# Stream 1's routing inside the first expert tiles, and state outputs as four products

### What does this kernel compute?

```python
h = tok(x)                       # 2x2 convolution, then a full attention (144 x 144) per image
h = h + lru(layernorm(h))        # s[t] = L * s[t-1] + gamma * B x[t], complex; out = Re(C s)
h = h + ffn(layernorm(h))        # causal attention with rotary positions, then experts
...
# experts, of flat = rmsnorm(x):
probs = softmax(flat @ router_w.T)                   # 8 experts
tp, ti = top_k(probs, 2); tp = tp / (sum(tp) + 1e-9)
out = sum_e weights[:, e] * (silu(flat @ w1[e].T) * (flat @ w3[e].T)) @ w2[e].T
```

### What does the change do?

Two parts change what is computed where; the calls of all engines are put in a new order besides.

State outputs: `unrotated` on GpSimd, its buffer `ab` and its semaphore are gone. TensorE takes the four parts of `turned_back` as they are, with a negated copy of C's real part made once at the start.

Routing of stream 1: its first two steps and its exponential move into the loop, one step per tile from tile 2 on (before: the third step in tile 0). The exponential becomes a tanh of half the argument on ScalarE and three steps on VectorE, exp(x) = 2 / (1 - tanh(x / 2)) - 1. Four tiles, not two, are issued ahead of the loop on TensorE and ScalarE, before the weights of stream 0's first chunk; three gates on VectorE, where it was two, stand between the last steps of stream 0's routing.

```diff
@@ constants, once
+            link(V.tensor_scalar(cneg[:, :], wt[:, R_CRE, :], -1.0, None, ALU.mult))
@@ TensorE
                 def states_out(h):
                     st, a = h // 2, h % 2
-                    pe.wait_ge(s_rc.sem, s_rc.half(r, 2, h))
-                    mm(bank(h, 0), wt[:, R_CRE, :], part(ab[st][:, 0], a), start=True, stop=False)
-                    mm(bank(h, 0), wt[:, R_CIM, :], part(ab[st][:, 1], a), start=False, stop=True).then_inc(s_y.sem, 1)
+                    t = t4[st]
+                    pe.wait_ge(s_rb.sem, s_rb.half(r, 1, h))
+                    mm(bank(h, 0), wt[:, R_CRE, :], part(t[:, 0], a), start=True, stop=False)
+                    mm(bank(h, 0), cneg[:, :], part(t[:, 1], a), start=False, stop=False)
+                    pe.wait_ge(s_rb.sem, s_rb.half(r, 2, h))
+                    mm(bank(h, 0), wt[:, R_CIM, :], part(t[:, 2], a), start=False, stop=False)
+                    mm(bank(h, 0), wt[:, R_CIM, :], part(t[:, 3], a), start=False, stop=True).then_inc(s_y.sem, 1)
@@ GpSimd
-                def unrotated(h):
...
                 inputs_sum(0)
-                unrotated(0)
                 inputs_sum(1)
                 inputs_sum(2)
-                unrotated(1)
                 inputs_sum(3)
-                unrotated(2)
-                unrotated(3)
@@ ScalarE
                     act.wait_ge(s_tk[st].sem, s_tk[st].at(r, 2))
-                    A(re[st][:, :, :], rl[st][:, :, :], ACT.Exp).then_inc(s_re.sem, 1)
+                    if st:
+                        A(re[st][:, :, :], rl[st][:, :, :], ACT.Tanh, scale=0.5).then_inc(s_re.sem, 1)
+                    else:
+                        A(re[st][:, :, :], rl[st][:, :, :], ACT.Exp).then_inc(s_re.sem, 1)
...
                 root(3, 3, rstd)
+                silu(0)
+                silu(1)
+                silu(2)
+                silu(3)
                 weights_high(0, 0)
                 weights_out(0)
-                router_exp(1)
-
-                silu(0)
-                silu(1)
-                for n in range(2, N):
+
+                for n in range(4, N):
                     silu(n)
+                    if n == 6:
+                        router_exp(1)
...
@@ VectorE
+                def exponents(k):
+
+                    e = re[1][:, :, :]
+                    if k == 0:
+                        dve.wait_ge(s_re.sem, s_re.at(r, 1, 1))
+                        V.tensor_scalar(e, e, -0.5, 0.5, ALU.mult, ALU.add).then_inc(s_th.sem, 1)
+                    elif k == 1:
+                        dve.wait_ge(s_th.sem, s_th.at(r, 1))
+                        V.reciprocal(e, e).then_inc(s_th.sem, 1)
+                    else:
+                        dve.wait_ge(s_th.sem, s_th.at(r, 2))
+                        V.tensor_scalar(e, e, -1.0, None, ALU.add).then_inc(s_th.sem, 1)
...
                 route(0, 14)
+                gate(0)
                 route(0, 15)
+                gate(1)
                 route(0, 16)
                 route(0, 17)
-                scale(3, flat, 2)
-                scale(3, flat, 3)
+                gate(2)
                 weights_low(0, 0)
-                route(1, 0)
-                route(1, 1)
-
-                gate(0)
-                gate(1)
+
                 for n in range(N):
-                    if n >= 2:
+                    if n >= 3:
                         gate(n)
...
-                    if n < TOPK - 1:
-                        route(1, 2 + n)
+                    if 2 <= n < TOPK + 3:
+                        route(1, n - 2)
+                    if 10 <= n < 13:
+                        exponents(n - 10)
@@ TensorE, before the loop
                 first_products(0)
-                var(3, 2)
-                project2(1, 3)
+                var(3, 3)
                 first_products(1)
-                var(3, 3)
+                router(1)
+                first_products(2)
+                first_products(3)
                 weights_rows(0, 0)
-                router(1)
                 broadcast(0)

-                for n in range(2, N + BATCH):
+                for n in range(4, N + BATCH):
```

More of the change, by code:

```diff
@@ L725, in _ @@
                 attn1_exp(1, 2)
+                attn1_out(1, 1)
+                attn1_exp(1, 3)
                 attn1_exp(0, 6)
                 attn1_out(0, 4)
-                attn1_exp(1, 3)
-                attn1_out(1, 1)
+                attn1_exp(1, 4)
+                attn1_out(1, 2)
+                attn1_exp(0, 7)
                 attn1_out(0, 5)
-                attn1_exp(0, 7)
-                attn1_out(1, 2)
-                attn1_exp(1, 4)
+                attn1_exp(1, 5)
                 attn1_out(0, 6)
                 square(0, 0)
-                attn1_exp(1, 5)
                 attn1_out(1, 3)
@@ L744, in _ @@
                 attn1_exp(1, 7)
+                attn1_out(1, 5)
                 log(0, 0, 1, rstd, 0, 1.0)
-                attn1_out(1, 5)
                 square(0, 2)
+                root(0, 1, rstd)
                 attn1_out(1, 6)
-                root(0, 1, rstd)
                 log(0, 0, 2, rstd, 0, 1.0)
@@ L780, in _ @@
                 attn2_out(1, 0)
+                attn2_exp(1, 2)
                 attn2_exp(0, 5)
-                attn2_exp(1, 2)
                 attn2_out(0, 3)
+                attn2_exp(1, 3)
+                attn2_out(1, 1)
+                attn2_out(0, 4)
                 attn2_exp(0, 6)
-                attn2_out(0, 4)
-                attn2_out(1, 1)
-                attn2_exp(1, 3)
+                attn2_out(1, 2)
+                attn2_exp(1, 4)
                 attn2_out(0, 5)
                 attn2_exp(0, 7)
+                attn2_out(1, 3)
@@ L790, in _ @@
+                attn2_out(0, 6)
+                attn2_exp(1, 5)
                 attn2_exp(0, 8)
-                attn2_out(0, 6)
-                attn2_out(1, 2)
-                attn2_exp(1, 4)
+                attn2_exp(1, 6)
+                attn2_out(1, 4)
                 attn2_exp(0, 9)
-                attn2_exp(1, 5)
-                attn2_out(1, 3)
                 attn2_out(0, 7)
+                attn2_out(1, 5)
+                attn2_exp(1, 7)
+                attn2_out(0, 8)
+                attn2_out(1, 6)
@@ L813, in _ @@
+                attn2_out(0, 10)
+                attn2_out(1, 8)
                 attn2_exp(1, 10)
-                attn2_out(1, 8)
+                attn2_out(0, 11)
                 log(3, 3, 0, rstd, 1, 1.0)
+                attn2_out(1, 9)
+                root(3, 0, rstd)
+                attn2_exp(1, 11)
                 square(3, 1)
-                attn2_exp(1, 11)
-                attn2_out(1, 9)
+                attn2_out(1, 10)
+                square(3, 2)
                 log(3, 3, 1, rstd, 1, 1.0)
-                root(3, 0, rstd)
@@ L821, in _ @@
                 root(3, 1, rstd)
-                attn2_out(1, 10)
+                attn2_out(1, 11)
+                log(3, 3, 2, rstd, 1, 1.0)
                 inputs_high(0, 0)
-                square(3, 2)
-                attn2_out(1, 11)
+                router_exp(0)
                 inputs_high(0, 1)
-                router_exp(0)
+                root(3, 2, rstd)
                 inputs_high(0, 2)
-                log(3, 3, 2, rstd, 1, 1.0)
-                root(3, 2, rstd)
                 square(3, 3)
@@ L833, in _ @@
                 root(3, 3, rstd)
+                silu(0)
+                silu(1)
+                silu(2)
+                silu(3)
                 weights_high(0, 0)
                 weights_out(0)
-                router_exp(1)
-                silu(0)
-                silu(1)
-                for n in range(2, N):
+                for n in range(4, N):
                     silu(n)
-                    if n < 2 + CH and r + 1 < ROUNDS:
-                        tap0(r + 1, n - 2)
+                    if n == 6:
+                        router_exp(1)
+                    if n < 4 + CH and r + 1 < ROUNDS:
+                        tap0(r + 1, n - 4)
                     for q in range(CHUNKS):
@@ L1159, in _ @@
                 attn1_weights(0, 2)
-                attn1_weights(1, 0)
+                attn1_max(1, 1)
                 attn1_max(0, 4)
                 attn1_weights(0, 3)
-                attn1_max(1, 1)
+                attn1_weights(1, 0)
                 attn1_max(0, 5)
                 attn1_close(0, 0)
+                attn1_weights(1, 1)
+                attn1_weights(0, 4)
+                attn1_max(0, 6)
                 attn1_max(1, 2)
-                attn1_weights(0, 4)
-                attn1_weights(1, 1)
-                attn1_max(0, 6)
                 attn1_weights(0, 5)
@@ L1172, in _ @@
                 attn1_max(0, 7)
+                attn1_weights(1, 2)
                 attn1_close(0, 1)
-                attn1_weights(1, 2)
                 attn1_max(1, 4)
+                attn1_weights(1, 3)
                 attn1_weights(0, 6)
-                attn1_weights(1, 3)
```

(200 more changed lines are left out.)

97 lines of the change are left out of this document (43 added, 54 removed).

### Where does the old version spend its time?

One profiled execution on the slowest core, in us unless ns is written; L12 is line 12 of the kernel. 1 busy time (PEld: TensorE's weight loads), 2 busy tenths in 40 slices (PEclk: granted clock), 3 DMA queues, 4 the chain that ended last, 5 costly groups with the idle time before them and its releaser, 6 DMA issues. The chain is left out here.

```text
span 921.1 us, 15930 instructions
## 1 busy us (share of the span) xinstructions
PE 823.7 (89%) x5278; PEld 588.0 (64%) x5278; DVE 768.4 (83%) x1728; ACT 516.2 (56%) x1630; POOL 220.3 (24%) x257
## 2 busy tenths in 40 slices
PE   1988998899997899799999699979999879988997
PEld 1655565777764655677776455668776555557785
DVE  7688887899879788799978888889996888878986
ACT  5644784644483587544457367654446536854443
POOL 8135201223105500122201530022320352012222
PEclk9998998899998999799999999989999899998999
DMA  5000000000100000000010000000000000000000
GB/s 197 2 1 1 1 1 1 1 1 14 26 15 1 1 1 1 1 1 1 15 39 2 0 1 1 1 1 1 15 1 14 2 0 1 1 1 1 1 15 14
DMA packets 11601, 9.09 MB, mean 10 GB/s; under 512 B 9856, under 2 KB 10112, under 8 KB 11520
## 3 DMA queue, kind: packets, MB, share of 16 engines
q1 hardware_dynamic: 11520, 8.08, 3.2%
HBM read 5.72 MB, written 2.36 MB: 9 GB/s over the span
## 5 line engine op out<-in xcount | busy, mean ns | idle before, releaser
L706 ACT ACTIVATE sg<-PS 128x384 f32<-128x384 f32 x264 | 129.1, 491 | 167.1 <-PE PS L1622 163.8
L1139 DVE TENSOR_TENSOR tg<-sg,PS 128x384 f32<-128x384 f32 x264 | 143.3, 548 | 23.9 <-ACT sg L706 20.0
L528 POOL TENSOR_TENSOR km<-tg,km 128x384 f32<-128x384 f32 x88 | 88.9, 1011 | 265.4 <-DVE tg L1139 265.4
L1148 DVE TENSOR_TENSOR km<-tg,km 128x384 f32<-128x384 f32 x176 | 120.9, 687 | 5.9
L1621 PE MATMUL PS<-xs,w1h 128*128 128x384 f32 x264 | 103.2, 391 | 11.4 <-ACT sg L706 10.2
L658 ACT ACTIVATE t<-PS,ex 128x128 f32<-128x128 f32 x256 | 91.4, 392 | 31.0 <-DVE ex L1019 25.5
L1636 PE MATMUL PS<-km,w2t 128*64 128x192 f32 x1056 | 105.3, 335 | 0.2 <-DVE km L1148 0.2
L1625 PE MATMUL PS<-xs,w3h 128*128 128x384 f32 x264 | 94.5, 358 | 1.6 <-DVE tg L1139 1.6
L1622 PE MATMUL PS<-xs,w1l 128*128 128x384 f32 x264 | 91.0, 345 | 0.0
L1626 PE MATMUL PS<-xs,w3l 128*128 128x384 f32 x264 | 90.7, 344 | 0.0
L1636 PEld LDWEIGHTS PS<-km,w2t 128*64 128x64 f32 x1056 | 68.0, 136 | 28.5 <-issue 21.0
(11 more groups left out here) (200 smaller groups left out, 1810.6 us busy)
## 6 DMA issues: line engine op xcount, KB each, us to landing
img<-in_x_dram SPq DMA_DIRECT2D x8, 288.0 KB, 3.8
out_dram<-ot SPq DMA_DIRECT2D x16, 144.0 KB, 2.5
km<-in_up_dram SPq DMA_DIRECT2D x2, 704.0 KB, 8.8
wt<-in_small_dram SPq DMA_DIRECT2D x1, 704.0 KB, 7.4
cst<-in_consts_dram SPq DMA_DIRECT2D x1, 544.0 KB, 5.4
w2t<-in_down_dram SPq DMA_DIRECT2D x1, 352.0 KB, 9.4
km<-in_small_dram SPq DMA_DIRECT2D x1, 192.0 KB, 6.0
km<-in_experts_dram SPq DMA_DIRECT2D x1, 64.0 KB, 7.1
```

What stands on the lines that cost most here:

```text
L528: nc.gpsimd.tensor_tensor(hh[:, n % HH], tg[:, n % 3], wbs[:, c % 2], ALU.mult).then_inc(s_hp.sem, 1)
L706: A(sg[:, n % 2], PS[:, n % 2, 0:CW], ACT.Silu).then_inc(s_sg.sem, 1)
L1139: V.tensor_tensor(tg[:, n % 3], sg[:, n % 2], PS[:, 2 + n % 2, 0:CW], ALU.mult).then_inc(s_tg.sem, 1)
L1148: V.tensor_tensor(hh[:, n % HH], tg[:, n % 3], wbs[:, c % 2], ALU.mult).then_inc(s_hd.sem, 1)
```

### What were the times without the change?

| what | before |
|---|---|
| time, median of 3 runs | 922.4 us (919.69 to 925.18) |
| the profiled execution's own time | 923.02 us |
| its span | 921.1 us |
| busy: TensorE (PE) | 823.7 us, 89% |
| busy: TensorE's weight loads (PEld) | 588.0 us, 64% |
| busy: VectorE (DVE) | 768.4 us, 83% |
| busy: ScalarE (ACT) | 516.2 us, 56% |
| busy: GpSimd (POOL) | 220.3 us, 24% |

### What was predicted before the run?

TensorE was taken as the bound inside the tiles, the handover as idle time it could fill; in the state outputs VectorE soon limits. 922.4 - 16 - 4 = about 902, said as 904 us, 8 times in 10 between 892 and 917.

### Did it help?

New time over old: 0.9954, so close to no change.

| what | before | after |
|---|---|---|
| time, median of 20 runs each | 920.64 us | 916.17 us |
| ratio, 95% interval | | 0.9954 (0.9941 to 0.9966) |
| the profiled execution's own time | 923.02 us | 917.72 us |
| its span | 921.1 us | 915.4 us |
| busy: TensorE / VectorE / GpSimd | 823.7 / 768.4 / 220.3 us | 835.6 / 752.2 / 186.7 us |

The account below looks back on a forecast made before the run.

Parts of the forecast that it names:

- The handover: From second attention to expert tiles: silus 0 to 3 about 4.9 us sooner, two further tiles ahead; 4 us per round, 16 in all.
- the 3.7 of three tiles: In the handover: at most three gated tiles can be held before the weights arrive, three times 81/66, or 3.7 us.
- The state outputs: GpSimd's two operations leave the chain, added products cost TensorE 13 us, VectorE soon limits: about 1 us per round, 4 in all.
- The new order of the attentions: Both attentions, their calls reordered: counted as nothing.
- The stall inside the tiles: TensorE stalls 2 us for stream 1's weights near tile 20; with other losses, 930 us; slower by over 0.5%: chance 0.06.

### Why was the prediction wrong?

The direction was right, the size was not: 904 us was forecast from 922.4, the measured pair is 920.64 and 916.17 us. The step that failed is the largest term of the sum, 4 us per round from the handover between the second attention and the expert tiles; it gave 0.15.

**The handover (forecast: 4 us per round; measured: 0.15).** The forecast said that silus 0 to 3 would follow the last root directly, 4.9 us sooner, and that three tiles could be held gated, so that the tile loop would end 4 us sooner. The silus came, and even sooner: the first one starts 6.5 us behind stream 0's first router step, where it was 14.6. But what releases the loop is the first tile that can be weighed and so give its buffer back, and that needs the expert weights. The change did not bring them sooner. They were ready 14.79 us behind the first router step, 1.7 us later than the 13.08 of before. Tiles held ahead of them gave 1.9 us back, not the 3.7 of three tiles, from 82.18 to 80.32 us from the weights to the last silu, and the two cancel. With the old handover put back into the changed kernel the weights were ready after 12.29 us and the time was 917.4 us, against 916.17: the new handover brought the weights 2.5 us later and gave nothing that can be told from noise.

**Main cause: the two extra tiles were put in front of the weights' own transposes, on a TensorE at half clock.** The weight rows were ready on VectorE at 378.71 us in round 1, and TensorE took them at 380.77, 2.06 us later, behind tiles 2 and 3. Two gates ahead of the last router steps on VectorE cost some 0.8 us more (from the first router step to the rows 9.38 us, 8.59 with the gates behind). Moving the weights in front of tiles 2 and 3 and the gates behind the router steps, with the same silus, same routing and same tiles, took the kernel to 902.8 us, 13.4 us below the changed one, and gave the missing 4 us per round in handover and tiles (95.26 us before the change, 91.38). Part of that gain went through the clock, whose half-clock stretch fell from 13.7 to 6.8 us. Between two kernels that kept the full clock there, the order is worth 1.5 us per round (91.90 and 90.37 us). Three lists were moved at once; the share of each was not measured by a run of its own.

**The half clock, which the forecast did not price, is the other half of that cause.** TensorE's granted clock was at 0.5 for 13.7 us in each handover of rounds 1 to 3, from 377.2 to 390.8 us in round 1; before the change it was 6.8 to 10.2 us. Ahead of the fall TensorE had been busy for 2.44 us of the 5 from 372 to 377 us, waiting for the last of stream 0's inputs (1.27 us) and for stream 1's last normalisation (0.45 and 0.84 us); before the change it was busy for 4.57 us of the same 5, and its clock fell at 379.1 us, in a later pause. The early tiles, which were to fill idle time, ran in this stretch: a matmul of 384 columns took 0.52 us in place of 0.33, the first six second products 2.19 in place of 1.20. With nine unused products per round in the idle spots, and the order of the weights as in the change, the clock never fell in the handover and the kernel took 908.7 us. A kernel with the changed handover and GpSimd's join put back had 4.6 us of half clock there on the mean and took 93.3 us for handover and tiles, against 95.11. By the Trainium skill, "TensorE: Matmul & The Clock Gate", Part 1, the gate follows how busy the engine has been and throttled is its default state; the traces of this handover agree, with half clock behind the thin stretch and full clock with the unused products in it. One fall elsewhere does not look like this, and what set it stays open: in the kernel with the weights first and unused products, the clock fell at 486.7 us with TensorE busy for 4.62 of the 5 us before. The two costs overlap: removed together they take 4.7 us per round off handover and tiles, alone 3.7 (order) and 3.2 (clock).

**The state outputs (forecast: 1 us per round; measured: 1.75 us in the profiled pair, and not a property of the products alone).** TensorE's added work was mis-sized: 13 us were forecast, at 0.41 us for a product, but 0.41 us is the length of one of the two records that each product leaves. At full clock the products start 0.48 us apart (at 293.15, 293.63, 294.12 and 294.60 us in round 1), some 15.5 us for the 32 that were added; TensorE's busy time rose by only 11.9 us, with less half clock in the same span. GpSimd's waits went away. First attention and states went from 64.47 to 62.72 us per round, and with the join put back the changed kernel took 922.5 us, 6.3 more, and 66.06 us per round in this stage. But the four products alone, on the kernel before, took 921.1 us (ratio 0.9993, 0.9968 to 1.0018). What moves this stage is mostly the clock: wherever it had no half clock it took 62.6 to 62.8 us, in the old order and in the new one, and with 10.2 us of it 65.4 to 67.6. No run with the join had this stage at full clock, so what the join costs by itself stays open; with 10.2 us of half clock the stage took 65.4 and 65.9 us with the join, and 67.3 to 67.6 us with the products. What sets the clock there stays open too: a kernel with the same instructions in this stage had 3.4 and 10.2 us of half clock in rounds where the changed one had none.

**The new order of the attentions (forecast: nothing).** It was not nothing, but mixed. The last projection ends 1.9 us sooner behind the state outputs (66.12 us against 68.03), yet the first router step of stream 0 comes 0.9 us later (63.82 against 62.93). Of this 0.5 us show with the join in place (63.39 in the new order) and 0.7 with the products in place (63.11 in the old one). The first is of use only to stream 1. That stream 0's units were moved behind some of stream 1's is the likely reason; it was not tried alone.

**The stall inside the tiles (forecast as the way to a slower kernel).** TensorE was to wait for stream 1's weights near tile 20, since their routing now ends there. Nothing of it shows: from silu 20 to silu 65 round 1 took 55.08 us, before the change 55.17. The routing inside the loop, with its tanh and three VectorE steps, cost nothing that shows. The tanh brought no table load either: four loads stand at the silu's line as before. By the Trainium skill, "ScalarE: Activation LUTs", "Table sets: the hidden batching unit", tables come as named sets, and tanh is in several of them; the trace agrees in that a tanh between two silus needs no load.

### What carries over to other kernels?

Before work is put into a gap, find what ends the gap: here it was a chain to the expert weights that passes through VectorE, TensorE and ScalarE twice, and whatever was put ahead of a link of that chain, on any engine's list, lengthened it. Put the links first and the filling between them; the same work in that order was worth 13 us, in part through the clock. Read the granted clock of the gap, and price work that moves into it at that clock; on a lightly used TensorE a few unused products can pay for themselves. Full clock in one stage does not secure it in the next: with the weights first, adding such products took the last half clock out of the handovers, yet the state stages had 23.9 us of it, and the whole was no faster (905.75 and 902.81 us). So judge by the whole time.

### What did the runs show of the hardware?

- TensorE's clock fell without a long pause. The longest gap in the five microseconds ahead of the fall at 377.2 us was 1.27 us, and TensorE was busy for 2.44 of them. In the kernel with the weights first and unused products it fell at 486.7 us, where the longest gap in the 12 us before was 0.38 us. But for those that the end of the span cut short, the stretches at half clock lasted between 3.4 and 13.7 us.
- The same instructions met different clocks: the first attention and state stage with the four products, in the new order, ran at full clock in three rounds of the changed kernel, and with 3.4 to 10.2 us of half clock in rounds of others.
- More work made the kernel faster: nine unused products per round, 916.2 to 908.7 us.
- The same kernel varies with its clock. The one with the four products alone took 913.64 us in a run with a mean granted clock of 0.977 and 925.04 us with 0.963. The Trainium skill, "TensorE: Matmul & The Clock Gate", Part 1, says that the start of the full clock differs from run to run; the spread is in line with that, but no trace shows where the clock of these two runs fell.
- One fp32 product appears as two matmul records: two unused products before the broadcast are the x4 of L1628, 1.16 us. A mean per record is therefore not the time of a product.
- VectorE was held up by GpSimd's work beside it: the weighing of a 128x384 tile (L1161), both of its inputs in SBUF, took 0.56 us alone, 0.90 us where GpSimd worked during 0.49 us of it, and 1.39 us where it did during 0.98 us.
